# Last self attention: query-key projection moved up one turn, second input buffer, statistics a turn down, epsilon inside the root

**Trace summary.** One profiled execution on the slowest core, in us unless ns is written; L12 is line 12 of the kernel. 1 busy time (PEld: TensorE's weight loads), 2 busy tenths in 40 slices (PEclk: granted clock), 3 DMA queues, 4 the chain that ended last, 5 costly groups with the idle time before them and its releaser, 6 DMA issues.

```text
span 749.9 us, 15698 instructions
## 1 busy us (share of the span) xinstructions
PE 681.1 (91%) x5692; PEld 554.4 (74%) x5692; DVE 537.7 (72%) x1089; ACT 317.6 (42%) x603; POOL 85.6 (11%) x126
## 2 busy tenths in 40 slices
PE   6999999989999889995788669999999999999994
PEld 4777778877777568882454547888888888888884
DVE  2687667767888766767687575677777777777776
ACT  2444456653553543432555453334333333333331
POOL 0000111112443410001243110000000000000001
PEclk9999999999999999998999988999999999999998
DMA  8500000000000004301000102243334433443321
GB/s 291 203 2 2 1 2 23 23 2 2 1 2 2 1 3 127 99 28 43 1 2 1 43 1 59 57 124 99 98 101 125 117 98 98 113 119 110 98 77 56
DMA packets 19329, 46.01 MB, mean 61 GB/s; under 512 B 2949, under 2 KB 7173, under 8 KB 19278
## 3 DMA queue, kind: packets, MB, share of 16 engines
q1 hardware_dynamic: 19278, 45.31, 20.5%
HBM read 43.96 MB, written 1.35 MB: 60 GB/s over the span
## 4 chain that ended last, share of the span: by engine, by line
PE 76%; DVE 12%; ACT 5%; issue 4%; DMA 1%; POOL 1%; SPq 0%; DVEq 0%; ACTq 0%; POOLq 0%
PE T L1491 26%; PE S L1491 23%; PE OB L1491 13%; PE M L1491 10%; ACT PT L686 2%; DVE fm L1034 1%; ACT mv L629 1%; PE S L1666 1%; DVE X L1336 1%; PE OB L1697 1%; DVE mxp L1134 1%; DVE moved L1143 1%; DVE OU L1159 1%; DVE bst L1343 1%; DMA w_o<-in_w_o 1%
## 5 line engine op out<-in xcount | busy, mean ns | idle before, releaser
L757 ACT ACTIVATE hidh<-PT 128x512 fp32r<-128x512 f32 x82 | 52.1, 635 | 116.3 <-DVE PT L1313 116.3
L1491 PE MATMUL S<-blkl,hidh 128*128 128x256 f32 x328 | 93.3, 284 | 2.7 <-DVE hidl L1318 2.7
L1491 PE MATMUL S<-blkh,hidh 128*128 128x256 f32 x328 | 92.8, 283 | 0.0
L1491 PE MATMUL S<-blkh,hidl 128*128 128x256 f32 x328 | 92.8, 283 | 0.0
L763 ACT ACTIVATE SM<-T 128x512 f32<-128x512 f32 x82 | 49.1, 598 | 101.1 <-PE T L1491 101.1
L1491 PEld LDWEIGHTS S<-blkl,hidh 128*128 128x128 f32 x328 | 62.5, 191 | 7.0 <-ACT hidh L757 3.1
L1134 DVE TENSOR_REDUCE mxp<-S 128x8 f32<-128x1024 f32 x48 | 56.6, 1221 | 15.2 <-PE S L1491 15.2
L1491 PEld LDWEIGHTS S<-blkh,hidh 128*128 128x128 f32 x328 | 62.6, 191 | 3.7 <-issue 0.2
L1491 PE MATMUL T<-HTl,blkh 128*128 128x512 f32 x164 | 65.1, 397 | 0.0
L1491 PE MATMUL T<-HTh,blkl 128*128 128x512 f32 x164 | 65.1, 397 | 0.0
L1491 PE MATMUL T<-HTh,blkh 128*128 128x512 f32 x164 | 65.0, 396 | 0.0
(11 more groups left out here) (261 smaller groups left out, 1493.6 us busy)
## 6 DMA issues: line engine op xcount, KB each, us to landing
PR<-route_w SPq DMA_DIRECT2D x62, 256.0 KB, 3.8
blk<-in_blocks SPq DMA_DIRECT2D x41, 384.0 KB, 4.0
PR<-route_w SPq DMA_DIRECT2D x6, 512.0 KB, 4.0
CTXT<-in_ctxT SPq DMA_DIRECT2D x1, 1024.0 KB, 8.4
CTX<-in_ctx SPq DMA_DIRECT2D x1, 1024.0 KB, 11.9
out<-X SPq DMA_DIRECT2D x4, 256.0 KB, 2.2
X<-in_x SPq DMA_DIRECT2D x1, 768.0 KB, 6.6
w_qk<-in_w_qk SPq DMA_DIRECT2D x2, 256.0 KB, 3.9
```

The source lines that it names most:

```text
L757: act.activation(hidh[half][:, :], hidm[half][:, :], ACT.Copy).then_inc(s_hh, 1)
L1491: return pe.matmul(out_, lhsT, rhs, start=start, stop=stop, **kw)
```

**Old kernel.**

| what | value |
|---|---|
| time, median of 3 (lowest to highest) | 750.96 us (750.44 to 755.4) |
| the profiled execution: its time, its span | 751.8 us, 749.9 us |
| busy share of the span: PE, DVE, ACT, POOL | 91%, 72%, 42%, 11% |
| mean granted TensorE clock | 0.981 of full speed |
| first input transposes of ATTN1 on PE, last output projection of ATTN1 ends | 342.80 us, 421.15 us |
| busy in the stretch 374 to 382 us (8.00 us): PE, DVE, ACT, POOL | 6.81, 6.47, 4.36, 3.06 us |

**Computes.**

```python
def _feature_map(x, gamma, beta):
    return _layer_norm(x * gamma + beta)      # over the 16 values of a head
q = (hidden_states @ Wq.T).reshape(b, t, H, D)     # H = 16 heads, D = 16
k = (hidden_states @ Wk.T).reshape(b, t, H, D)
v = (hidden_states @ Wv.T).reshape(b, t, H, D)
q = _feature_map(q, gamma, beta)
k = _feature_map(k, gamma, beta)
q = q * D ** (-0.5)
attn = jnp.einsum('bqhd,bkhd->bhqk', q, k) ** 2
attn = jnp.where(mask, attn, 0.0)                  # causal
o = jnp.einsum('bhqk,bkhd->bqhd', attn, v)
z = jnp.sum(attn, axis=-1)
o = o / (jnp.swapaxes(z, 1, 2)[..., None] + EPS)
return o.reshape(b, t, H * D) @ Wo.T
...
x = _layernorm(x + _L1_attn_ref(x, ...), axis=-1)
```

**Modification.** The transposed inputs of ATTN1 go by turns into xT and rtT (a buffer of the router, unused here), and their transposes into bank T[1] instead of M. TensorE computes qk for batch i + 2 in turn i, at the end of the turn behind the scores, where it did so for batch i + 1 behind the transposes y; v for i + 1 takes that place, and a0 for i + 2 goes ahead of the scores. On ScalarE the input copy and the value copy go ahead of the root. The root takes the scale and the epsilon as its own scale and bias, so that a VectorE instruction over 32 values (L1029) falls away. The layer-norm statistics of a batch (and GpSimd's power) go into the next turn, with the output of that norm at the turn's end.

```diff
--- before.py
+++ after.py
@@ -88,7 +88,7 @@
     ROUTE0 = Phase("route0", dict(rt_ps=1, rt_sb=1, ht_m=1, ht_h=1, ht=1, lg_ps=1, lg_sb=1))
     RULE0 = Phase("rule0", dict(lg_e=1, r1=1, r2=1, r3=8, r4=1, r5=1, r6=1, cb=1, cbt_ps=2, cbt_sb=2), turns=1)
     MOE0 = Phase("moe0", dict(bst=8, bag=8, bve=2, bpw=2, x_out=8), turns=1)
-    ATTN1 = Phase("attn1", dict(attn, **norm, fm_c=1, fm_q=1, fm_v=1, fm_e=1, fm_p=1, fm_r=1, fm_y=1, yt_ps=1,
+    ATTN1 = Phase("attn1", dict(attn, **norm, fm_c=1, fm_q=1, fm_v=1, fm_p=1, fm_r=1, fm_y=1, yt_ps=1,
                                 qk_ps=1, qk_a=1, sub=2, exp=2, ze=1, **proj))
     XATTN1 = Phase("xattn1", dict(xt_ps=2, xt_sb=2, s_ps=1, mxr=1, mx=1, exp=1, pt_ps=1, pt_a=1, pr_ps=2, rec=1, rv=1,
                                   z_sb=4, bst=4, bag=4, bve=1, bpw=1, nb=1, x_out=4), turns=GROUPS)
@@ -125,6 +125,7 @@
         identb = sb("identb", [P, P], BF16)
         negb = sb("negb", [P, P], BF16)
         neghalf = sb("neghalf", [P, 32])
+        epsc = sb("epsc", [P, 1])
         lam = sb("lam", [P, 8])
         ones = sb("ones", [P, P])
         lamp = sb("lamp", [P, 2, KC])
@@ -199,7 +200,7 @@
         M = ctx.enter_context(nc.psum_tensor("M", [P, 512], F32))
         OB = ctx.enter_context(nc.psum_tensor("OB", [P, 512], F32))
 
-        N_INIT = 20
+        N_INIT = 21
         QUADS = [slice(32 * g, 32 * g + 32) for g in range(4)]
         LO, HI = slice(0, LAT), slice(LAT, P)
         ident = CONST[:, C_ID:C_ID + P]
@@ -291,6 +292,10 @@
         XT_SCALE = {"mla0": 0, "route0": 2}
         QB, FB, KBM = 4, 8, 10
 
+        def xt_of(ph, i):
+
+            return rtT if ph is ATTN1 and i % 2 else xT
+
         t0 = T[0][:, :].rearrange("p (k t) -> p k t", t=P)
         t1 = T[1][:, :].rearrange("p (k t) -> p k t", t=P)
 
@@ -484,6 +489,7 @@
             for j in range(6):
                 pool.memset(mr8[:, :, 2 + j:3 + j], -2.0 - j).then_inc(s_pinit, 1)
             pool.memset(cbs0[:, :, E0 - 1:E0], 1.0).then_inc(s_pinit, 1)
+            pool.memset(epsc[:, :], EPS).then_inc(s_pinit, 1)
             pool.wait_ge(s_cst, 16)
             pool.wait_ge(s_pinit, N_INIT)
 
@@ -536,6 +542,8 @@
                                    channel_multiplier=-1).then_inc(sems["sub"], 1)
 
             def turn(now, before, after, old, far, older):
+                if old and old[0] is ATTN1:
+                    d2(*old)
                 if now and now[0] is ATTN1:
                     masked(*now, 0)
                     masked(*now, 1)
@@ -550,7 +558,7 @@
                     masked(*now, 1)
                 if router(old) and not now:
                     low(*router(old))
-                if before:
+                if before and before[0] is not ATTN1:
                     d2(*before)
 
             def readout():
@@ -589,13 +597,13 @@
                     act.wait_ge(s_w["b"], NW["b"])
 
                 wait(act, ph, "xt_ps", i, 1)
-                src = M[:, 0:D].rearrange("p (k t) -> p k t", k=KC)
+                src = t1[:, 0:KC, :] if ph is ATTN1 else M[:, 0:D].rearrange("p (k t) -> p k t", k=KC)
                 if ph.name in XT_SCALE:
                     for k in range(KC):
                         ins = act.activation(xT[:, k, :], src[:, k, :], ACT.Copy, scale=col(XT_SCALE[ph.name] + k))
                     ins.then_inc(sems["xt_sb"], 1)
                 else:
-                    act.activation(xT[:, :, :], src, ACT.Copy).then_inc(sems["xt_sb"], 1)
+                    act.activation(xt_of(ph, i)[:, :, :], src, ACT.Copy).then_inc(sems["xt_sb"], 1)
 
             def head_pairs(i, src):
 
@@ -701,8 +709,8 @@
 
             def map_root(ph, i):
 
-                wait(act, ph, "fm_e", i, 1)
-                act.activation(fms[:, 3, :], fms[:, 2, :], ACT.Sqrt).then_inc(sems["fm_p"], 1)
+                wait(act, ph, "fm_v", i, 1)
+                act.activation(fms[:, 3, :], fms[:, 1, :], ACT.Sqrt, bias=epsc[:, 0:1], scale=1.0 / HD).then_inc(sems["fm_p"], 1)
 
             def router_xt(ph, i):
 
@@ -800,16 +808,14 @@
                     first_group()
                 if after:
                     map_square(*after)
+                if far:
+                    x_t(*far)
                 if after:
+                    values(*after)
                     map_root(*after)
                 if now:
                     weigh(*now, 0)
-                if after:
-                    values(*after)
-                if now:
                     weigh(*now, 1)
-                if far:
-                    x_t(*far)
 
             def turn(now, before, after, old, far, older):
                 if ATTN1 in [t_[0] for t_ in (now, before, after, far) if t_]:
@@ -1025,8 +1031,6 @@
                 if part == 1:
                     wait(dve, ph, "fm_q", i, 1)
                     dve.tensor_reduce(fms[:, 1, :], fm2[:, :, :], AX_X, ALU.add).then_inc(sems["fm_v"], 1)
-                    wait(dve, ph, "fm_v", i, 1)
-                    dve.tensor_scalar(fms[:, 2, :], fms[:, 1, :], 1.0 / HD, EPS, ALU.mult, ALU.add).then_inc(sems["fm_e"], 1)
                 if part == 2:
                     wait(dve, ph, "fm_p", i, 1)
                     dve.reciprocal(fms[:, 0, :], fms[:, 3, :]).then_inc(sems["fm_r"], 1)
@@ -1227,6 +1231,7 @@
                 else:
                     wait(dve, ph, "pr_ps", i, 1)
                     dve.tensor_tensor(z[:, :], OB[:, 0:D], at(X, i), ALU.add).then_inc(sems["z_sb"], 1)
+                    return
                 layernorm(ph, i)
 
             def splitter(m):
@@ -1358,11 +1363,11 @@
                     dve.tensor_scalar(MKN[:, :, :], MK[:, :, :], -NEG, NEG, ALU.mult, ALU.add).then_inc(s_mk2, 1)
 
             def turn(now, before, after, old, far, older):
-                if ATTN1 in [t_[0] for t_ in (now, before, after, far) if t_]:
+                if ATTN1 in [t_[0] for t_ in (now, before, after, far, old) if t_]:
                     if after:
                         feature_map(*after, 0)
                     if old:
-                        x_out(*old)
+                        layernorm(*old)
                     if before:
                         turned(*before)
                     if after:
@@ -1371,6 +1376,8 @@
                         divided_in_blocks(*before)
                     if after:
                         feature_map(*after, 2)
+                    if old:
+                        x_out(*old)
                     if before:
                         d2(*before)
                     return
@@ -1507,11 +1514,12 @@
                     wait(pe, ph, "xcur", i, 1)
                 if ph is ATTN1:
                     wait(pe, MOE0, "x_out", 0, i + 1)
-                wait(pe, ph, "va_sb", i)
+                wait(pe, ph, "qk_a" if ph is ATTN1 else "va_sb", i - 1 if ph is ATTN1 else i)
                 wait(pe, ph, "xt_sb", i)
                 src = xcur if ph is MLA0 else X[:, i, :]
+                bank = T[1] if ph is ATTN1 else M
                 for k in range(KC):
-                    ins = pe.transpose(M[:, k * P:k * P + P], src[:, k * P:k * P + P], ident)
+                    ins = pe.transpose(bank[:, k * P:k * P + P], src[:, k * P:k * P + P], ident)
                 ins.then_inc(sems["xt_ps"], 1)
 
             def free0(ph, i):
@@ -1622,17 +1630,19 @@
                 w = wv("w1_qk")
                 wait(pe, ph, "xt_sb", i, 1)
                 wait(pe, ph, "fm_c", i)
-                over_k(T[0][:, :], lambda k: xT[:, k, :], lambda k: w[:, k, :]).then_inc(sems["qk_ps"], 1)
+                over_k(T[0][:, :], lambda k: xt_of(ph, i)[:, k, :], lambda k: w[:, k, :]).then_inc(sems["qk_ps"], 1)
 
             def v(ph, i):
 
                 w = wv("w1_v")
-                over_k(M[:, 256:512], lambda k: xT[:, k, :], lambda k: w[:, k, :]).then_inc(sems["v_ps"], 1)
+                wait(pe, ph, "va_sb", i)
+                over_k(M[:, 256:512], lambda k: xt_of(ph, i)[:, k, :], lambda k: w[:, k, :]).then_inc(sems["v_ps"], 1)
 
             def y(ph, i):
 
                 wait(pe, ph, "fm_y", i, 1)
                 wait(pe, ph, "qk_a", i)
+                wait(pe, ph, "xt_sb", min(i + 2, NB))
                 y = fm1[:, :, :].rearrange("p h d -> p (h d)")
                 for c_ in range(4):
                     ins = pe.transpose(T[1][:, c_ * P:c_ * P + P], y[:, c_ * P:c_ * P + P], ident)
@@ -1911,19 +1921,15 @@
                 if now:
                     y(*now)
                 if after:
-                    qk(*after)
+                    v(*after)
                 if before:
                     weighted(*before)
+                if far:
+                    a0(*far)
                 if now:
                     scores_of(*now)
-                if before:
-                    outputs(*before)
-                if after:
-                    v(*after)
-                if before:
-                    o_t(*before)
                 if far:
-                    a0(*far)
+                    qk(*far)
                 if before:
```

**After the run.** New time over old: 0.9849, so faster.

The changed kernel takes 739.12 us (median of 4 runs, 734.49 to 744.01) against 751.25 us before (4 runs, 750.44 to 755.40). The ratio is 0.9849, 95% interval 0.9812 to 0.9887: faster by 1.5%, and faster than the range I gave (741 to 748 us). The profiled execution after has a span of 738.4 us (time 740.50 us), 11.5 us shorter than the 749.9 us before.

What follows compares the result with a forecast made beforehand. It took a ring between TensorE and VectorE to bound the attention turns, with no engine full. Gains of 4 us in five periods, 2.5 in the first turns and 0.3 in the drain sum to 6.8: 744.2 us, range 741 to 748.

Steps and rivals of the forecast that it cites:

- all that follows moves up unchanged: Everything behind the attention, second experts included, was to start earlier but take as long as before: no gain there.
- The attention: Attention in sum: 6.8 us less, 4 from five periods, 2.5 from the first turns, 0.3 from the drain.
- The ring: TensorE-VectorE loop in attention turns: 7.98 us falls to about 6.95, value projection (0.86) replacing query-key projection (1.72), small VectorE instruction gone.
- What the ring gave way to: Full attention turns: TensorE's 6.81 us and VectorE's 6.47 less 0.18 lie close, so waits make a turn 7.2 us.
- The first turns: Attention up to the first weighted values: 2.5 us less, the second batch's query-key projection (3.02 us) done early.
- The charge: First turns: third batch's projection stands ahead of the second transposes, so the gain is 2.5 us, not 3.
- The drain: End of the attention, after the five full periods: keeps its chain, save some 0.3 us.
- The rival for a slower end: TensorE stays at low clock two turns longer, each growing over 4 us: 752.5 us; chance of slower by over 1% 0.04.

**Why the prediction was right about the attention and wrong about the time.**

- **The main cause.** About 12 us fell away by two causes that have nothing to do with each other. The turns of the attention were a ring between TensorE and VectorE, in which each waited for the other: transposes of the map, projection of the next batch and weighted values on the one, division and feature map on the other. The query-key projection taken out of this ring gave some 7 us: with this move alone the kernel took 743.68 us against 751.26. The new 4-byte tensor gave the rest, 4.6 us by the two expert stages of the traces: it moves all later tensors by 32 bytes, and a unit of 24 expert matmuls, of which there are 16 ahead of the attention and 66 behind it, goes from 4.24 to 4.18 us. The whole change without that shift took 745.62 us, with it 739.12.
- **The step that failed** is "all that follows moves up unchanged": my 744.2 us, with a range of 741 to 748 us, held a gain of 6.8 us in the attention and none in the experts, and the expert stage ahead was silently taken as unchanged too. I priced the new tensor at nothing, since it holds one value a partition. The stage with the second experts was 3.55 us shorter: it took 318.43 to 321.60 us in the four kernels whose T matmuls kept the old pace and 316.14 to 317.71 us in the three with all later tensors moved by 32 bytes. The first experts ended 1.07 us earlier, of which the pace explains some 0.8 us (16 units, 4.22 to 4.17 us there); their end by itself scatters too much to show it, 336.72 to 340.14 us at the old pace. Moving the four tensors of split expert weights alone by 32 bytes, from 32 bytes past a multiple of 64 onto one, brought the six matmuls of a unit into tile T from 1.40 to 1.37 us and the kernel to 744.27 us; moving everything by 64 bytes left them at 1.40. Without the shift the time, 745.62 us, lies inside that range and 1.4 us from the figure.
- **The attention, right in sum, in part by luck.** I counted 6.8 us and the rows show 6.87: the five turns came out near, and the errors of the first turns (+1.8 us) and of the drain (-1.6 us) cancel.
- **The ring, right.** I added up a ring of 6.95 us once the projection (1.72 us) gives way to the value projection (an estimated 0.86 us, measured 0.87), took 7.2 us a turn in place of 7.98, and so 4 us in five turns. The rows show 36.13 us for five, 7.23 each, and a gain of 3.80 us. With the layer-norm statistics and the output of that norm put back into their old places the ring itself shows: 7.01 us a turn.
- **What the ring gave way to, right only in part.** I went from 6.95 to 7.2 us because TensorE's 6.81 and VectorE's 6.29 us of work lie close behind. That the figure fits is luck: the 0.2 us are of the change's own making. The output of the norm, put at the turn's end, stands behind GpSimd's mask and takes 1.18 us instead of 0.41, and VectorE becomes the chain, busy for 7.59 of 8 us. With the statistics put back a turn took 7.01 us and the kernel 736.92 us. The Trainium skill, "SBUF — State Buffer", section "Who interferes with whom", says that a VectorE instruction with two SBUF inputs (beside a GpSimd instruction that reads SBUF), or one in a two-port mode, as a tensor_scalar may be, is shut out for the whole length of a GpSimd instruction that holds the shared port. The trace agrees: the output ended 0.15 us behind the mask. In which mode it ran no run shows.
- **The first turns, mis-sized.** I counted 2.5 us: the second batch's projection, 3.02 us on the chain, would be done early, less a charge for the third batch's, which I put ahead of the second transposes. They gave 4.33 us, and 4.2 to 4.4 us in each of the three other kernels with the projection moved. The charge is what failed. Before, the third batch's projection too stood on the chain, 1.98 us right ahead of the first weighted values, and my sum left that row out; after, it runs beside ScalarE's squares and GpSimd's masks, so both came off. The low clock did not decide it: in the changed kernel it falls on the first batch's projection (3.75 us), but with the projection moved and nothing else it was full throughout and the first turns took 21.64 us, as against 21.54. The Trainium skill, "TensorE: Matmul & The Clock Gate", Part 1, says that the throttled state is the default and that activity releases it; the rows agree, the granted clock going from 0.50 to 1.00 after TensorE had worked from 342.99 us on.
- **The drain, wrong in sign.** I counted a gain of 0.3 us; it lost 1.26 us, nearly all in its first turn. There the weighted values took 1.97 us instead of 1.05, with a granted clock of 0.56 in the stretch from 399 to 402 us, after TensorE had been busy for 1.13 of the 3.00 us ahead of it. The kernel with the same order of work and the tensor declared last had no such dip: the weighted values took 1.11 us and the drain 13.81 us against 13.41 before. So some 0.9 us go with the dip and some 0.4 us with the order: there too the weighted values stood behind the slowed output of the norm (1.19 us) and the residual sum. With the statistics put back, and no dip, the drain took 13.27 us. Where the clock dips was not set by any run: one trace each.
- **The rival for a slower end**, a low clock for two turns longer, did not come: the clock was full in all five full turns. By its own figures (6.81 us times 3.02/1.72 is 11.96 us, against 7.2) it would have given 753.7 us, not 752.5.

**What to carry to other kernels.**

A ring across engines is worth opening where the rows show no engine full, and the shorter ring can be added up from the rows beforehand (6.95 us here, 7.01 measured); but read the whole chain of the first turns, and look at what the new order puts beside a GpSimd instruction on VectorE, for here that took back 0.2 us a turn. A declaration is part of a change: when a tensor is added, the operands of the matmuls that fill the span may move, so compare the pace of untouched loops before crediting a gain to the edit. To measure an edit by itself, declare new tensors last.

**What was not expected of the hardware.**

- The float32r matmuls of 128 by 512 into T took 389 ns each with the split weights on a multiple of 64 bytes and 394 to 396 ns with them 32 bytes past one (mean over 560 to 700 us, changed kernel and kernel before); six in a row 1.36 against 1.40 us. The S rows gained most (1.44 to 1.40 us) when only the weights moved and the hidden values, their other operand, did not. Which operand's place counts there, and why, was not tried; nor why the place counts at all.
- The time of one and the same kernel scatters by more than most of these effects: the kernel before ran from 744.08 us (mean granted clock 0.987) to 755.87 us (0.972), the changed one from 734.49 us (0.983) to 744.01 us (0.972). The pace of the units and of the turns in one trace tells smaller effects apart than the medians do; the end of the first experts, 336.72 to 340.14 us at one pace, does not.
